# A two-layer graph attention kernel: seven tiles' destination gathers ahead of each layer's barrier, and the last bias added to x instead of by a matmul

**Profile.** The page is one execution under the profiler, slowest core; times in us unless marked ns, Lnnn a source line. Parts: engine busy times, 40 slices in busy tenths (PEclk is TensorE's granted clock), DMA queues, the critical chain, the costliest instruction groups (busy, mean ns, idle before and its releaser), DMA issues.

```text
span 3114.2 us, 52107 instructions
## 1 busy us (share of the span) xinstructions
PE 2737.7 (88%) x18192; PEld 2592.8 (83%) x18193; DVE 2170.6 (70%) x5445; ACT 1116.9 (36%) x2044; POOL 1440.1 (46%) x1434
## 2 busy tenths in 40 slices
PE   8999999489999999999999559899999995118998
PEld 8999999389999999999999458899999994117776
DVE  6887786467666666666666358788888885886662
ACT  2222222233333333333333135555556553102333
POOL 6760122574444444444311376666666621006776
PEclk9999999699999999999999779999999997558999
DMA  3343454244445444444453135666666665006887
GB/s 114 123 131 128 138 155 129 90 117 115 138 123 139 120 138 117 130 125 134 121 139 113 58 109 182 200 212 213 212 207 219 212 215 184 0 0 121 144 145 132
DMA packets 242575, 431.35 MB, mean 139 GB/s; under 512 B 98311, under 2 KB 118807, under 8 KB 242305
## 3 DMA queue, kind: packets, MB, share of 16 engines
q1 hardware_dynamic: 161904, 292.64, 29.3%
q0 software_dynamic: 80400, 135.28, 19.5%
HBM read 305.86 MB, written 161.36 MB: 150 GB/s over the span
## 4 chain that ended last, share of the span: by engine, by line
PE 63%; DVE 16%; issue 6%; POOL 6%; DVEq 5%; DMA 2%; ACT 1%; POOLq 1%; SPq 0%; ACTq 0%
PE ps L1310 10%; PE ps L1312 9%; PE ps L1311 9%; PE ps L1337 4%; PE ps L1273 3%; PE ps L1275 3%; PE ps L1274 3%; PE ps L1324 3%; PE ps L1325 3%; PE ps L1326 3%; PE ps L1351 2%; PE ps L1352 2%; PE ps L1350 2%; POOL dst_att L876 2%; POOL src_att L876 2%
## 5 line engine op out<-in xcount | busy, mean ns | idle before, releaser
L1310 PE MATMUL ps<-w_hi,act_hi 128*128 128x344 f32 x1896 | 620.2, 327 | 0.0
L1312 PE MATMUL ps<-w_hi,act_lo 128*128 128x344 f32 x1896 | 606.0, 320 | 0.0
L1311 PE MATMUL ps<-w_lo,act_hi 128*128 128x344 f32 x1896 | 605.5, 319 | 0.0
L876 POOL DMA_INDIRECT near_h<-h_rows,src_ok x158 | 161.2, 1020 | 617.6 <-DVEq L1903 588.8
L876 POOL DMA_INDIRECT src_att<-att_rows,src_ok x316 | 306.5, 970 | 163.5 <-issue 95.8
L1089 ACT ACTIVATE act_hi<-ps 128x1024 fp32r<-128x1024 f32 x158 | 161.5, 1022 | 611.4 <-PE ps L1337 611.3
L876 POOL DMA_INDIRECT dst_att<-att_rows,dst_ok x316 | 334.5, 1059 | 92.5 <-issue 92.5
L1324 PE MATMUL ps<-fc_hi,act_hi 128*128 128x256 f32 (+1 forms) x1264 | 367.9, 291 | 0.0
L1325 PE MATMUL ps<-fc_lo,act_hi 128*128 128x256 f32 (+1 forms) x1264 | 367.6, 291 | 0.0
L1326 PE MATMUL ps<-fc_hi,act_lo 128*128 128x256 f32 (+1 forms) x1264 | 366.2, 290 | 0.0
L1310 PEld LDWEIGHTS ps<-w_hi,act_hi 128*128 128x128 f32 x1896 | 357.8, 189 | 1.5
(11 more groups left out here) (392 smaller groups left out, 6081.1 us busy)
## 6 DMA issues: line engine op xcount, KB each, us to landing
own<-h_rows SPq DMA_DIRECT2D x158, 512.0 KB, 4.3
h_rows<-h_out SPq DMA_DIRECT2D x79, 512.0 KB, 2.9
h_rows<-result SPq DMA_DIRECT2D x79, 512.0 KB, 5.2
x_in<-in_x_dram SPq DMA_DIRECT2D x78, 256.0 KB
x_plus<-in_x_dram SPq DMA_DIRECT2D x78, 256.0 KB, 4.3
hot_rows<-hots_of SPq DMA_DIRECT2D x79, 192.0 KB, 1.9
hots_of<-hot_rows SPq DMA_DIRECT2D x79, 192.0 KB
out_dram<-result SPq DMA_DIRECT2D x40, 256.0 KB, 3.9
```

Of the source, the lines that this page charges most:

```text
L876: pool.indirect_dma_start(out=to, out_offset=None, in_=rows_of, in_offset=bass.IndirectOffsetOnAxis(ap=index, axis=0), bounds_check=end, o ...
L1310: pe.matmul(cols, act_hi[:, g % 2, a], w2_hi[:, k, w], start=(k == 0), stop=False)
L1311: pe.matmul(cols, act_hi[:, g % 2, a], w2_lo[:, k, w], start=False, stop=False)
L1312: mm = pe.matmul(cols, act_lo[:, g % 2, a], w2_hi[:, k, w], start=False, stop=(k == KH - 1))
```

**Timings so far.**

| what | value |
|---|---|
| time, median of 3 runs | 3118.62 us (3114.39 to 3121.16) |
| the profiled execution, its span | 3116.13 us, 3114.2 us |
| PE busy, DVE busy, POOL busy | 2737.7, 2170.6, 1440.1 us |
| mean granted clock of PE | 0.931 |
| layer two begins | 1753 us |
| chain that ended last, by engine | PE 63%, DVE 16%, issue 6%, POOL 6% |
| the fcb matmuls (L1321), 2000 to 2550 us | x111, median 367 ns of one |

**Computes.**

```python
def gat_conv(x, src, dst, W, att_src, att_dst, bias):      # 10000 nodes, 20000 edges, 4 heads of 256
    h = (x @ W).reshape(N, HEADS, HID)
    a_src = jnp.sum(h * att_src, axis=-1)
    a_dst = jnp.sum(h * att_dst, axis=-1)
    e = jax.nn.leaky_relu(a_src[src] + a_dst[dst], NEG_SLOPE)
    m = jax.ops.segment_max(e, dst, num_segments=N)
    e = jnp.exp(e - m[dst])
    s = jax.ops.segment_sum(e, dst, num_segments=N)
    alpha = e / (s[dst] + 1e-16)
    msg = alpha[:, :, None] * h[src]
    out = jax.ops.segment_sum(msg, dst, num_segments=N)
    return out.reshape(N, HEADS * HID) + bias

h = jax.nn.relu(gat_conv(_layernorm(x), src, dst, W1, att_src1, att_dst1, b1))
h = jax.nn.relu(gat_conv(h, src, dst, W2, att_src2, att_dst2, b2))
x = x + (h @ fcW + fcb)                                    # 1024 -> 512
# then: layer norm, gates = xn @ gate_w, Sinkhorn over tokens and 8 experts, the top tokens of
# each expert through its 512 x 512 matrix, scattered back and added to x
```

**Modification.** The destination attention values of a tile's edges belong to nodes of that tile. They are stored a second time, for the first seven tiles, in a small tensor of their own (att_start), and POOL gathers them from there ahead of the barrier into the second half of a buffer that is now allocated earlier. The first batch has four tiles instead of two, and the batches of the first tiles run at the steps that the general rule gives. The clears of several buffers move from POOL to DVE. In layer one SyncE loads each tile of x, POOL adds fcb to it and SyncE stores it (x_fcb); layer two loads that instead of x, and its product has no fcb matmul. fcb's part of the gates is added to gate_base once. ScalarE's table for log and exp is loaded ahead of the layers. The core of the diff:

```diff
-BATCHES = [(0, 2), (2, 2), (4, 3), (7, 3), (10, 4), (14, 5), (19, 7)] + [(t, min(8, NT - t)) for t in range(26, NT, 8)]
+BATCHES = [(0, 4), (4, 3), (7, 3), (10, 4), (14, 5), (19, 7)] + [(t, min(8, NT - t)) for t in range(26, NT, 8)]
+EARLY_BATCHES = 2
+EARLY_TILES = BATCHES[EARLY_BATCHES][0]
+        att_start = [dram(f"att_start{n}", (EARLY_TILES * P, ATT)) for n in (1, 2)]
+        x_fcb = dram("x_fcb", (NPAD, D))
...
         def stage_of(b, stage):
-            if b < 3:
-                return ((-6, -5, -4, -3), (-4, -3, -2, -1), (-1, 0, 1, 1))[b][stage]
             return BATCHES[b][0] - 6 + stage
...
             def att_store(n, part):
                 _, a, b = ATT_STORES[n][part]
                 sp.dma_start(att_rows[n][a * P:b * P, :].rearrange("(t p) a -> p t a", p=P), att[n][:, a:b, :]).then_inc(att_stored, 16)
+                if part == 0:
+                    sp.dma_start(att_start[n].rearrange("(t p) a -> p t a", p=P), att[n][:, 0:EARLY_TILES, :]).then_inc(att_first, 16)
...
                 def x_rows(t):
-                    if not 0 <= t < NT or n == 0:
+                    if not 0 <= t < NT:
+                        return
+                    rows = P if t < NT - 1 else LAST
+                    if n == 0:
+                        if t >= 2:
+                            sp.wait_ge(x_fcb_stored, 16 * (t - 1))
+                        sp.dma_start(x_plus[0:rows, t % 2, :], x[t * P:t * P + rows, :]).then_inc(x_again_got[t % 2], 16)
                         return
                     if t >= 2:
                         sp.wait_ge(copied, 3 * NT + 2 * (t - 1))
-                    rows = P if t < NT - 1 else LAST
-                    sp.dma_start(x_plus[0:rows, t % 2, :], x[t * P:t * P + rows, :]).then_inc(x_again_got[t % 2], 16)
+                    sp.dma_start(x_plus[:, t % 2, :], x_fcb[t * P:(t + 1) * P, :]).then_inc(x_again_got[t % 2], 16)
+                def x_store(t):
+                    if not 0 <= t < NT or n == 1:
+                        return
+                    sp.wait_ge(x_added, t + 1)
+                    sp.dma_start(x_fcb[t * P:(t + 1) * P, :], x_plus[:, t % 2, :]).then_inc(x_fcb_stored, 16)
...
                 for i in range(-2, NT + 2):
+                    x_store(i - 1)
                     x_rows(i + 1)
...
+            def early_dst(n):
+                pool.wait_ge(att_first, 16 * (n + 1))
+                for t in range(EARLY_TILES):
+                    att_of(n, t, dst_ok, dst_att, att_start[n], start_end)
+            pool.wait_ge(hot_used, COUNT_STEPS)
+            pool.memset(src_att, 0.0)
+            pool.memset(dst_att, 0.0)
+            pool.drain()
+            early_dst(0)
             pool.drain().then_inc(phase, 1)
             pool.wait_ge(phase, 5)
-            pool.memset(src_att[:], 0.0)
-            pool.memset(dst_att[:], 0.0)
-            pool.memset(same[:], 0.0)
-            pool.memset(m_att[:], 0.0)
-            pool.memset(half_neg[:], -0.5)
-            pool.iota(iota_wide[:], pattern=[[1, 2 * P]], base=0, channel_multiplier=0, allow_small_or_imprecise_dtypes=True)
...
+                def x_bias(t):
+                    if not 0 <= t < NT or n == 1:
+                        return
+                    if t == 0:
+                        pool.wait_ge(small_in, 16)
+                    pool.wait_ge(x_again_got[t % 2], 16 * (t // 2 + 1))
+                    pool.tensor_tensor(x_plus[:, t % 2, :], x_plus[:, t % 2, :], fcb_rows[:], ALU.add).then_inc(x_added, 1)
...
                 for t in range(4):
-                    att_of(t, src_ok, src_att)
-                    att_of(t, dst_ok, dst_att)
+                    att_of(n, t, src_ok, src_att, att_rows[n], nodes_end)
                 if n == 0:
-                    pool.memset(near_h[:], 0.0)
-                    pool.memset(near_q[:], 0.0)
-                    pool.memset(x_plus[:], 0.0)
-                    pool.drain()
+                    pool.wait_ge(buffers_cleared, 1)
                 rows_of(0)
                 rows_of(1)
...
                     for t in range(done, upto):
-                        att_of(t, src_ok, src_att)
+                        att_of(n, t, src_ok, src_att, att_rows[n], nodes_end)
                         if upto - done == 1:
                             power(i - 1)
-                        att_of(t, dst_ok, dst_att)
+                        if t >= EARLY_TILES:
+                            att_of(n, t, dst_ok, dst_att, att_rows[n], nodes_end)
                     done = max(done, upto)
+                    x_bias(i - 1)
                     rows_of(i + 4)
+                if n == 0:
+                    early_dst(1)
+                    for b in range(EARLY_BATCHES):
+                        pool.wait_ge(att_got[nth_batch(1, b) % 2], 64 * tiles_in_slot(1, b) - 32 * BATCHES[b][1])
...
             act.wait_ge(phase, 5)
+            act.preload_act_table_set("natural_log_exp_and_others")
...
                     cols = bank(q % 3)[:, 0:w.stop - w.start]
-                    pe.matmul(cols, one_rows[:], fcb_rows[:, w], start=True, stop=False)
                     for k in range(KH):
                         a = slice(k * P, (k + 1) * P)
-                        pe.matmul(cols, act_hi[:, g % 2, a], fc_hi[:, k, w], start=False, stop=False)
+                        pe.matmul(cols, act_hi[:, g % 2, a], fc_hi[:, k, w], start=(k == 0), stop=False)
...
+            dve.memset(near_h[:], 0.0)
+            dve.memset(near_q[:], 0.0)
+            dve.drain().then_inc(buffers_cleared, 1)
+            dve.memset(same[:], 0.0)
+            dve.memset(m_att[:], 0.0)
+            dve.memset(half_neg[:], -0.5)
+            dve.tensor_copy(iota_wide[:, 0:P], iota[:])
+            dve.tensor_scalar(iota_wide[:, P:2 * P], iota[:], float(P), None, ALU.add)
+            dve.tensor_copy(fcb_gate[:], folded(KH))
...
+                    dve.tensor_tensor(gate_base[:], gate_base[:], fcb_gate[:].rearrange("p (o e) -> p o e", o=1).to_broadcast((P, NT, EXPERTS)), ALU.add)
```

More of the change, by code:

```diff
@@ L171, in gnn_ffn_kernel @@
         half_step = sbw("half_step", [P, 1])
+        att_pair = sbw("att_pair", [P, 2 * 2 * 2 * BATCH_MOST * ATT])
+        src_att, dst_att = (att_pair[:, a:a + 4 * BATCH_MOST * ATT].rearrange("p (s c t a) -> p s c t a", s=2, c=2, a=ATT)
+                            for a in (0, 4 * BATCH_MOST * ATT))
+        hot_lo = att_pair[:, 0:PER_STEP * P].bitcast(BF16).rearrange("p (u n) -> p u n", n=P)
         ix_got = [sem("ix_got0"), sem("ix_got1")]
@@ L193, in gnn_ffn_kernel @@
         fcb_wide = stage[:, 2, 0:D]
-        att_rows_in = sbe("att_rows_in", [2 * KH + KD, P])
         prod = sbe("prod", [P, H])
+        att_rows_in = prod[0:2 * KH + KD, 0:P]
         wa_f = sbe("wa_f", [P, KH, 2 * HEADS])
@@ L203, in gnn_ffn_kernel @@
         before_me = sbe("before_me", [P, 1])
-        hot_lo = sbe("hot_lo", [P, 2 * PER_STEP, P], BF16)
         hot_hi = sbe("hot_hi", [P, 2 * PER_STEP, 2 * TT], BF16)
@@ L246, in gnn_ffn_kernel @@
         wa_part = sem("wa_part")
-        gate_got = sem("gate_got")
-        gate_summed = sem("gate_summed")
         fc_turned = sem("fc_turned")
@@ L270, in gnn_ffn_kernel @@
         att_stored = sem("att_stored")
+        att_first = sem("att_first")
         early.close()
@@ L280, in gnn_ffn_kernel @@
         half_mask = sbg("half_mask", [P, HEADS])
-        src_att = sbg("src_att", [P, 2, 2, BATCH_MOST, ATT])
-        dst_att = sbg("dst_att", [P, 2, 2, BATCH_MOST, ATT])
         edge_terms = sbg("edge_terms", [P, 4, 2, CHAINS])
@@ L335, in gnn_ffn_kernel @@
         m_msg = result[:, 1, :]
[L337 to L340, removed]
+        fcb_rows = sbg("fcb_rows", [P, D])
+        fcb_gate = sbg("fcb_gate", [P, EXPERTS])
         first_row = sbg("first_row", [P, 1])
@@ L352, in gnn_ffn_kernel @@
         small_in = sem("small_in")
+        buffers_cleared = sem("buffers_cleared")
         rows_made = sem("rows_made")
@@ L382, in gnn_ffn_kernel @@
         x_again_got = [sem("x_again_got0"), sem("x_again_got1")]
+        x_added = sem("x_added")
+        x_fcb_stored = sem("x_fcb_stored")
         var_ready = sem("var_ready")
@@ L616, in _ @@
             sp.dma_start(att_rows_in[2 * KH:2 * KH + KD, :], fcb.rearrange("(k p) -> k p", p=P)).then_inc(att_in[0], 16)
-            sp.dma_start(gate_in[:], gate_w[0].rearrange("(k p) e -> p k e", p=P)).then_inc(gate_got, 16)
+            sp.dma_start(gate_in[:], gate_w[0].rearrange("(k p) e -> p k e", p=P)).then_inc(att_in[0], 16)
             for n in range(KD):
@@ L728, in overfull_tile @@
                     if n == 1:
-                        sp.dma_start(x_plus[0:rows, 0, :], x[bass.ds(t * P, rows), :]).then_inc(m_x_got, 16)
+                        sp.dma_start(x_plus[:, 0, :], x_fcb[bass.ds(t * P, P), :]).then_inc(m_x_got, 16)
                     first = sp.value_load(table[0:1, 0, bass.ds(t, 1)], min_val=0, max_val=E)
@@ L755, in gat_layer @@
                 if n == 0:
```

(61 more changed lines are left out.)

**Outcome.** Faster: a run takes 0.9% less time than it did.

The changed kernel took 3090.23 us (median of 4 runs, 3086.89 to 3091.37); the kernel before took 3117.91 us beside it (median of 4, 3114.39 to 3121.16). The ratio is 0.991, with a 95% interval of 0.9894 to 0.9926: 27.7 us faster (by the interval, 23 to 33 us). Its profiled execution took 3089.30 us, with a span of 3087.6 us and a mean granted clock of 0.934.

The account below looks back on a forecast made before the run. POOL's gather issue was taken to bound each layer's start, TensorE the rest. The terms 20 + 17 + 15 + 1 - 2 = 51 us gave 3118.6 - 51 = 3068 us, range 3050 to 3090.

Parts of the forecast that it names:

- layer two's body: Layer two after its ramp: two bias matmuls a tile go, 2 x 79 x 0.12 = 19 us, of which 15 us counted.
- the pass over x: Layer one: POOL's add and 512 KB more a tile cost nothing while TensorE is full, about 2 us in the ramp.
- its way to a slower kernel: Layer one: add ahead of row gathers, x store ahead of SyncE's issues, each tile 1 us longer, 3147 us; chance 0.03 slower.
- Layer one's ramp: Start of layer one: 14 gathers (18 us) and clears (about 8 us) leave POOL's chain; 20 of 26 us counted.
- Layer two's ramp: Start of layer two: the same 14 gathers move into 63.71 us of POOL idle, 18 us, of which 17 counted.
- the table load: ScalarE's table for log and exp, loaded ahead of the layers: a gain of 1 us.

**Why the prediction was right in direction and too large.**

The forecast was 3068 us, 51 us faster; the kernel became 27.7 us faster and took 3090.23 us, just over the upper end of the range, 3090 us. Below, the lead is how much sooner a kernel reaches a tile's act_lo than the kernel before does, in one profiled execution of each. Act_lo is the instruction of VectorE that opens a tile's product. The ramp is the start of a layer, to its eleventh tile in layer one and its fifth in layer two; the body is the rest.

**What the change is worth, and what took it back.** The destination gathers ahead of the barriers are worth as much as the whole gain: with them put back behind the barriers, and all else of the change left in, the kernel took 3116.73 us, as long as the kernel before (ratio 1.0003, 0.9993 to 1.0012). All else is a balance: in that kernel layer two's body was 14.1 us shorter than before, and layer one's eleventh tile came 10.4 us later. What kept the gain from being larger is the pass over x in layer one: with that pass begun eight steps later and nothing else altered the kernel took 3075.63 us instead of 3090.23 us.

**The failed step: the pass over x.** The prediction said that TensorE is full in layer one, so that the add and the 512 KB a tile cost nothing there but about 2 us in the ramp, a figure that no row stood behind. In the body this held: from the eleventh to the thirty-second tile the lead stays at 4.7 us. In the ramp it cost 15.8 us, eight times the term: that much more lead the kernel had at its eleventh tile when the pass began later. TensorE ran dry there (busy for 1.2 of the 15 us from 650 to 665 us), because the add is not an independent piece of work: POOL does it behind 12 gathers of 1.3 us each, SyncE waits for it 34.2 us in program order, and behind it in SyncE's order stand the stores that free VectorE's result buffers. With the add ahead of those gathers, and nothing else altered, the wait fell to 19.4 us, 8.9 us of the 15.8 came back and the kernel took 3076.86 us. The other 6.9 us lie where the second add stands on the chain of waits in the same way; that they are all the wait's is not shown. The prediction had this very chain as its way to a slower kernel, but priced it as 1 us a tile in the body, where POOL idles, and not once in the ramp, where POOL has 12 gathers (16 us) to issue ahead of the add.

SyncE's store of x also has to land before its next load of x, 2.03 us on the chain. The Trainium skill's page "DMA: Bandwidth & Descriptors", in its section "Anatomy of one DMA — SWDGE (gpsimd) path", puts a transfer's fixed cost at about 2.0 us and most of that down to the receipt of the write at its target. It says so of transfers that POOL issues, and its time for the bytes on top (256 KB at 436 GB/s, 0.6 us) would make this one about 2.6 us, an estimate from that page. This store is SyncE's, and the trace has 2.03 us for it on the chain and a median of 2.0 us over all 79, so the measurement is shorter than that sum.

**Layer one's ramp.** I counted 20 us for 14 gathers and the clears. With the pass over x out of the way the lead at the eleventh tile is 22.8 us, 22.5 us of it gained since the first stage's end: the term was sound, and it shows only without the pass in the ramp. The fourth tile's row gather came 18.5 us sooner in the changed kernel (630.70 to 612.23 us) while its act_lo came 2.4 us sooner: most of what POOL gained, TensorE didn't see.

**Layer two's ramp.** I counted 17 us and it gained 12.9 (the lead grew from 3.2 to 16.1 us). POOL waits 6.82 us for the first tile's messages, as it has only two buffers for row gathers. Of 18.2 us of gathers taken out, that gives back more than a third. With the gathers put back behind the barriers the ramp is 10.9 us longer, and the other 2.0 us came from the rest of the change.

**Layer two's body.** I counted 15 us, it gained 12.6. With 158 matmuls of that size put back, 8.7 us of it returned in the trace, and the time rose by 10.9 us. I had taken the 0.12 us at which one follows another in the chain; in this body one cost 55 to 69 ns. Part of it disappears in TensorE's waits for VectorE, 32.5 us between 2000 and 2550 us without those matmuls and 27.2 us with them. What is left of the 12.6, 4.0 us by the traces, was not foreseen and stays open.

**Around it.** Adding fcb to the gates' base is one more VectorE operation of 818 ns, at 1071.3 us, and the lead shrinks once by 1.5 us, from the thirty-second to the thirty-third tile (at 1078.8 us). From layer two's last act_lo to the log of the gates the changed kernel is 4.2 us faster: 1.28 us of that is the table load that no longer stands in the chain. The rest goes with POOL's drain at the end of the layer, 8.30 us before and 4.37 us in the changed kernel. It is long again (8.30 us) in the kernel whose gathers were put back behind the barriers, and there the stretch takes 27.7 us instead of 24.3. So that part goes with the early gathers; the mechanism stays open.

**What stays open.** Two stretches that the change hardly touches went against it in the two profiled executions: 2.0 us in the first stage and 6.4 us behind the log of the gates. The first stage's last product matmul started between 557.4 and 561.5 us in the six kernels profiled, on both sides of the kernel before's 557.8. The stretch behind the log took 486.4 us before and between 487.2 and 496.4 us in the five others. With one trace of each kernel I can't say whether that is scatter or a small real loss.

The terms add up to the profiled difference: -2.0 + 6.7 (layer one's ramp) - 1.5 + 12.9 + 12.6 + 4.2 - 6.4 = 26.5 us, which is the 26.6 us between the two spans but for rounding.

**What to carry to other kernels.**

Work that is given to an idle engine isn't free when another engine's in-order queue waits for it: look up what stands behind that wait, and look in the ramp, where the "idle" engine has a backlog, not in the steady state. Where a queue has to pick up such a product, let the side pass begin after the ramp or put the producer ahead of the backlog; here that was worth 14.6 and 13.4 us, on top of a change of 27.7. And moving work ahead of a barrier pays only until the next buffer limit: 14 gathers (18 us) left the issuer's ramp in each layer, and it then waited 6.3 and 6.8 us for its buffers.

**What the runs showed of the hardware.**

A 256-column or 264-column matmul shows as 326 ns (median), follows its neighbour by 0.12 us in the chain, and cost 55 to 69 ns of the time when 158 of them were added; its own duration overstates that five to six times. The 128 x 512 add on POOL takes 1.30 us (median of 79), and the lead over the kernel without it stays the same to 0.1 us from the eleventh to the thirty-second tile and from the thirty-third to the last. The granted clock between 640 and 680 us was 0.83 in the changed kernel, where TensorE was busy 26.17 of 40 us, and 1.00 (2.4 GHz) with the pass over x begun later, where it was busy for all 40; from 660 to 665 us, after 10 us with TensorE busy for 0.60 us, it was 0.50 (1.2 GHz).
